# Relative products, evictions and rectifier reordered at the seam between two image pairs, and two banks of values moved to ScalarE alone

## The diff under test

R0, the first relative product of the next pair, moves from behind the first last-layer projection to right behind Q7, and waits for seven taken banks of queries in place of eight; R1 takes over the wait for all eight. Q4 and Q5 come before the rectifier step Y0, so that ScalarE evicts their banks first. The parts p0, p1, p2 each come a place earlier and p3 is done in the seam, with its copies issued by ScalarE there, where p3 and its copies had been in the first attention step. The value banks V6 and V7 are copied wholly by ScalarE; VectorE had copied half of each.

```diff
-               "P3 H2 V2 V3 H3 P4 V4 V5 H4 V6 V7 H5 M0 M1 H6 H7 Y0 Q4 Q5 Y1 Q6 M2 Q7 M3 Y2 B0 B1 B2 B3 F0 R0 p0 F1 R1 "
-               "p1 Y3 R2 p2 F2 R3 F3 R4")
+               "P3 H2 V2 V3 H3 P4 V4 V5 H4 V6 V7 H5 M0 M1 H6 H7 Q4 Q5 Y0 Y1 Q6 M2 Q7 R0 M3 Y2 B0 B1 B2 B3 "
+               "p0 F0 R1 p1 Y3 F1 R2 p2 F2 R3 p3 F3 R4")
...
+V_DVE = 6
 PARTS_AT = 0
-PARTS_DONE = 3
+PARTS_DONE = 4
...
                 if k == NB:
                     pe.wait_ge(v_act.sem, v_act.at(it, NW // 4))
-                    pe.wait_ge(v_dve.sem, v_dve.at(it, NW // 4))
+                    pe.wait_ge(v_dve.sem, v_dve.of(it, lt, V_DVE))
...
             if job == "R":
                 if k == 0:
+                    pe.wait_ge(q_taken.sem, q_taken.of(it, lt, CH * NB - 1))
+                if k == 1:
                     pe.wait_ge(q_taken.sem, q_taken.of(it, lt, CH * NB))
                     pe.wait_ge(k_taken.sem, k_taken.of(it, lt, CH * NB))
...
                 act.wait_ge(v_ready.sem, v_ready.at(it, k + 1))
-                for h2 in range(2):
-                    dst, src = v_views(lt, k, 0, h2)
-                    last = nc.scalar.activation(dst, src, ACT.Copy)
+                for w2 in range(1 if lt is None or k < V_DVE else 2):
+                    for h2 in range(2):
+                        dst, src = v_views(lt, k, w2, h2)
+                        last = nc.scalar.activation(dst, src, ACT.Copy)
...
-            if job == "p" and k == 1:
-                act_parts(act, lt, 1, 0)
+            if job == "p" and k in (1, 3):
+                act_parts(act, lt, 1, k // 2)
...
-                if lt is not None and n == PARTS_AT:
-                    act_parts(act, lt, 1, 1)
...
-            if job == "V":
+            if job == "V" and (lt is None or k < V_DVE):
                 dve.wait_ge(v_ready.sem, v_ready.at(it, k + 1))
```

More of the change, by code:

```diff
@@ L270, in build @@
         v_act = signal("v_act", NW // 4)
-        v_dve = signal("v_dve", NW // 4)
+        v_dve = signal("v_dve", V_DVE, NW // 4)
         parts_ready = signal("parts_ready", 2 * CH)
@@ L387, in build @@
         block = ctx.enter_context(nc.Block())
-        OWN0, OWN_GN, OWN_START, OWN1, OWN3 = 43, 7, 7, 48, 12
+        OWN0, OWN_GN, OWN_START, OWN1, OWN3 = 43, 7, 8, 48, 12
         OWN_ROW = 8
@@ L454, in pe_start @@
                     pe.wait_ge(v_act.sem, v_act.at(it, k - 3))
-                    pe.wait_ge(v_dve.sem, v_dve.at(it, k - 3))
+                    pe.wait_ge(v_dve.sem, v_dve.of(it, lt, k - 3))
                 w, cols = (wvc, 2 * HP * DC) if lt is None else (wv, 2 * HP * DH)
@@ L632, in pe_attention @@
                 pe.wait_ge(v_act.sem, v_act.at(it, NW // 4))
-                pe.wait_ge(v_dve.sem, v_dve.at(it, NW // 4))
+                pe.wait_ge(v_dve.sem, v_dve.of(it, lt, NW // 4))
             else:
```

## What the kernel has to compute

```python
x = x + _L0_conv_ref(_gn(x), ...)                  # 16 images of 32 x 32 tokens, 128 channels
t = _to_tokens(x)
t = t + _L1_attn_ref(_ln_t(t), ...)                # four layers of helper(), float32
t = t + _L1_ffn_ref(_ln_t(t), ...)

def _swin(x, Wqkv, Wout, bout, Wrel, rcb, rpb, pos):     # 8 heads of 32, windows of 64 tokens
    qkv = (x @ Wqkv.T).reshape(b, n, HEADS, DKEY, 3)
    q, k, v = ...
    rel_k = (pos @ Wrel.T).reshape(2 * WIN - 1, HEADS, DKEY).transpose(1, 0, 2)
    content = jnp.einsum('bhwtd,bhwsd->bhwts', q + rcb, k) * DKEY ** (-0.5)
    rel_logits = jnp.einsum('bhwtd,hpd->bhwtp', q + rpb, rel_k)
    attn = jax.nn.softmax(content + _rel_shift(rel_logits), axis=-1)
    out = jnp.einsum('bhwts,bhwsd->bhwtd', attn, v)
    return out @ Wout.T + bout

def helper(x, i):
    x = x + _swin(_ln(x, ln1g[i], ln1b[i]), ...)
    h = _ln(x, ln2g[i], ln2b[i]) @ W1[i].T + b1[i]
    h = jax.nn.relu(_dwconv(h, Wdw[i], bdw[i]))          # width 3 along the tokens
    return x + h @ W2[i].T + b2[i]
```

## The kernel as it stood

| | |
|---|---|
| median of 3 runs | 4918.0 us (4914.52 to 4923.77) |
| the profiled execution | 4920.59 us, span 4918.8 us |
| TensorE matmuls busy | 4399.6 us (89%) |
| VectorE busy | 3684.5 us (75%) |
| ScalarE busy | 2131.2 us (43%) |
| GpSimd busy | 949.7 us (19%) |
| the chain of work that ended last, by engine | PE 56%, DVE 19%, ACT 10%, issue 9% |

### One profiled run, no edit

The page is one execution under the profiler, slowest core; times in us unless marked ns, Lnnn a source line. Parts: engine busy times, 40 slices in busy tenths (PEclk is TensorE's granted clock), DMA queues, the critical chain, the costliest instruction groups (busy, mean ns, idle before and its releaser), DMA issues.

```text
span 4918.8 us, 167454 instructions
## 1 busy us (share of the span) xinstructions
PE 4399.6 (89%) x69572; PEld 3527.6 (72%) x69572; DVE 3684.5 (75%) x8857; ACT 2131.2 (43%) x3774; POOL 949.7 (19%) x1221
## 2 busy tenths in 40 slices
PE   7999799999988999999889999999898999999687
PEld 5777577777776777777767777777677777777465
DVE  7888677777767777777777777777778777777456
ACT  3333344444444444444444444444444434444333
POOL 4444111111111111111111111111111111111355
PEclk9999799999999999999989999999999999999799
DMA  2222211111111111111211111111122222222253
GB/s 66 69 69 72 60 46 46 46 46 46 46 52 49 42 49 46 46 45 46 52 38 37 43 51 49 47 49 49 26 63 56 58 62 62 54 62 70 58 145 90
DMA packets 401315, 271.04 MB, mean 55 GB/s; under 512 B 20381, under 2 KB 382613, under 8 KB 400629
## 3 DMA queue, kind: packets, MB, share of 16 engines
q1 hardware_dynamic: 380149, 194.00, 14.6%
q10 hardware_dynamic: 20480, 67.13, 5.6%
HBM read 125.01 MB, written 68.94 MB: 39 GB/s over the span
## 4 chain that ended last, share of the span: by engine, by line
PE 56%; DVE 19%; ACT 10%; issue 9%; SPq 2%; DMA 1%; POOL 1%; ACTq 1%; DVEq 0%; POOLq 0%
PE ps L547 11%; PE ps L599 6%; PE ps L624 6%; PE ps L611 5%; PE ps L497 5%; PE ps L583 5%; PE ps L529 4%; DVE Vd L1113 4%; ACT qf L846 3%; PE ps L563 3%; ACT kT L856 2%; PE ps L442 2%; PE ps L752 2%; PE ps L471 2%; DVE QC L1136 1%
## 5 line engine op out<-in xcount | busy, mean ns | idle before, releaser
L1155 DVE TENSOR_REDUCE mx<-ps 128x8 f32<-128x512 f32 x640 | 439.2, 686 | 494.2 <-PE ps L599 446.7
L547 PE MATMUL ps<-QA,RA 128*128 128x32 bf16 x8192 | 676.6, 177 | 73.1 <-ACT relT L883 24.1
L547 PEld LDWEIGHTS ps<-QA,RA 128*128 128x128 bf16 x8192 | 628.7, 96 | 106.9 <-issue 42.4
L547 PE MATMUL ps<-QC,RC 128*128 128x32 bf16 x8192 | 670.7, 177 | 8.1 <-issue 8.1
L547 PE MATMUL ps<-QA,RB 128*128 128x32 bf16 x8192 | 670.9, 177 | 3.8 <-issue 3.7
L547 PEld LDWEIGHTS ps<-QA,RB 128*128 128x128 bf16 x8192 | 630.1, 96 | 12.4 <-issue 11.0
L547 PEld LDWEIGHTS ps<-QC,RC 128*128 128x128 bf16 x8192 | 627.8, 96 | 5.1 <-issue 5.1
L1411 POOL TENSOR_SCALAR rstd<-mv 128x4 f32<-128x4 f32 x320 | 84.4, 264 | 2782.1 <-DVE mv L1041 2536.9
L923 ACT ACTIVATE PT<-ps 128x512 f32<-128x512 f32 x640 | 381.4, 596 | 518.8 <-PE ps L611 518.6
L624 PE MATMUL ps<-Vd,PT 128*64 128x66 f32 (+1 forms) x10240 | 448.2, 232 | 25.6 <-DVE osb L1172 23.2
L1159 DVE TENSOR_TENSOR S<-ps,mx 128x512 f32<-128x512 f32 x640 | 442.5, 691 | 21.9
(11 more groups left out here) (176 smaller groups left out, 9268.7 us busy)
## 6 DMA issues: line engine op xcount, KB each, us to landing
xs<-a_scr SPq DMA_DIRECT2D x64, 512.0 KB, 6.3
xr<-a_scr SPq DMA_DIRECT2D x64, 512.0 KB, 6.5
a_scr<-xr SPq DMA_DIRECT2D x48, 512.0 KB
t_scr<-xr SPq DMA_DIRECT2D x32, 512.0 KB, 4.0
QC<-QA ACTq DMA_DIRECT2D x64, 256.0 KB, 3.7
QA<-QA ACTq DMA_DIRECT2D x64, 256.0 KB, 3.4
QC<-kE ACTq DMA_DIRECT2D x64, 256.0 KB, 3.6
QA<-kE ACTq DMA_DIRECT2D x64, 256.0 KB, 5.2
```

Source lines behind the costliest of these rows:

```text
L547: last = nc.tensor.matmul(dst, r[:, hp, 2 * (WIN - 1 - t):2 * (2 * WIN - 1 - t)], q[:, hp // 2, hp % 2, t, :], start=i == 0, stop=i == 2, ...
L1155: own.made(nc.vector.tensor_reduce(mx[:, n % 2, :], bank, AX_X, ALU.max))
```

## On the chip

Change in run time: -2.6%.

The changed kernel takes 4796.62 us (median of 4 runs, 4785.4 to 4801.56) against 4920.89 us before (4914.52 to 4941.61): a ratio of 0.9737, 95% interval 0.9703 to 0.9771. That ratio is worth 129 us; the two medians lie 124 us apart. The forecast was 4831 us, and the time is in its range; the gain is nearly half as large again as the 87 us that its sum gave.

The account below looks back on a forecast made before the run. TensorE was taken to set the seam's end, held by VectorE's value copies and ScalarE's late evictions. Terms 0.6 + 0.9 + 1.3 = 2.8 us a seam, times 31 seams, gave 87 us: 4831 us expected, between 4788 and 4888 us.

Parts of the forecast that it names:

- TensorE sets the end in the seam, and orders of work hold it: In the seam: TensorE sets the end but is held twice, before Q4 by VectorE's value copies, then by ScalarE's late evictions.
- R0 fills its own 1.05 us of waiting, with the early evictions 1.3 us a seam: After Q7: R0 fills the 1.05 us in which TensorE waited; overlapping with the early evictions, 1.3 us counted for both.
- Evicting Q4 and Q5 ahead of the rectifier gets its 1.06 us out of the way: ScalarE in the seam: evicting Q4 and Q5 first takes the rectifier's 1.06 us out of the way; within the shared 1.3 us.
- Of the 1.94 us of waiting for the values 0.6 us are won: Before Q4: four copies go from VectorE to ScalarE, delaying hidden-layer evictions; 0.6 us of 1.94 us idle counted as won.
- The shorter gap leaves the clock up, 0.9 us a seam: Behind Q4's idle time: a shorter gap should keep TensorE's clock up, up to 1.5 us, of which 0.9 us counted.
- p3 and its copies leave the attention: nothing counted: First attention steps: p3 and its copies leave, but TensorE is little held by them there, so nothing counted.
- ScalarE's extra copies make a seam 1 us longer and the kernel 4950 us: Strongest opposing case: ScalarE's 1.56 us more paces the seam, early R0 delays the final residual; 4950 us; 6% for slower.

## Review

### Why the prediction came out in range and still missed where the time was

The main cause of the 129 us is the order of the seam's tail. With only the relative products and last projections reordered (R0 right behind Q7, F1 between R1 and R2), the kernel took 4857.86 us, a ratio of 0.9874, so 62 us of the gain; with only this order put back in the changed kernel it took 4828.69 us, and 41 us were lost. Which of the two moves does how much was not separated. The second cause is p3, a step that splits the queries into bf16 parts: with only p3 and its copies moved from the attention into the seam the kernel took 4888.91 us, 34 us less. Both together, with the values halved and the rectifier step first as before, are worth 110 us (4813.23 us), near their sum of 96 us, given intervals of about 11 us each. The values and the early evictions of Q4 and Q5 add the last 20 us, which the intervals barely tell from nothing.

- **"TensorE sets the end in the seam, and orders of work hold it": right.** 79.2 us of the shorter span are its idle time and 46.7 us its busy time, most of that at a better clock.
- **"R0 fills its own 1.05 us of waiting, with the early evictions 1.3 us a seam": the term was mis-sized, and its reason is not where the time was.** The reordered tail alone gave 62 us over 31 seams, 2.0 us each. R0's wait for the queries' evictions is still there: 26.9 us in all before, 16.7 us with the tail alone, 26.2 us in the changed kernel. The new order removes what the forecast did not price: the third projection waited for a rectifier step that stood behind an eviction and two DMA issues on ScalarE (22.2 us in all before, 4.1 us after), and the third relative product waited in each seam for the second's eviction from the one shared bank (0.69 us each, gone from 24 seams). Strict alternation hides both there. From Q4 to the end of R4 a seam fell from 25.84 to 23.24 us. In the last layer's seven seams R0's early place costs instead: its eviction waits for an addition on VectorE, and the next product with it, 14.5 us in all.
- **"Evicting Q4 and Q5 ahead of the rectifier gets its 1.06 us out of the way": it does not, beside the moved values.** With the rectifier step put back ahead of them the kernel took 4769.82 us, 27 us faster than the full change. The seam up to R0 is as long with the step put back as without (46.11 and 46.14 us), so the early evictions bring nothing there. With the values halved, as the kernel before has them, they do: the stage from Q4 to R0 is 8.78 us with the early evictions and 9.51 us without. Most of the 27 us lie in the attention, where the clock was low for less time; why is not shown.
- **"Of the 1.94 us of waiting for the values 0.6 us are won": right in kind, too large.** ScalarE's extra copies delay the hidden layer's last product: 2.33 us idle there in place of 0.66 and 1.94 us at two places. From the transposes to Q4 the seam is 37.6 us in place of 37.9 us, so 0.3 us. With the values halved again, everything else changed, the kernel took 4794.39 us, no different from the full change.
- **"The shorter gap leaves the clock up, 0.9 us a seam": the gap is not shorter but longer, so the reason failed.** After the same 2.33 us the granted clock was 0.69 over the next 3.3 us in one seam and 1.00 in another. At this place it fell in 20 of 31 seams before and in 16 after. The total at 1.2 GHz fell from 489.4 to 418.0 us and TensorE's busy time by 46.7 us, or 1.5 us a seam, but little of it is here: 17 of the 71 us lie between the gap and the first relative product or last projection, 27 us in the tail (30.7 to 3.4 us) and 7 us in the attention behind the seam. The last 20 us lie outside these stretches, where the kernels built differ by up to 24 us among themselves. With the values alone moved the mean granted clock was 0.949, as before. So this term came out on the right side by luck. The Trainium skill, "TensorE: Matmul & The Clock Gate", section "What's actually happening", says that the chip looks at activity on a schedule of its own, so that one kernel meets it at differing phases; the two seams agree with that.
- **"p3 and its copies leave the attention: nothing counted": wrong.** It is 34 us alone, and 31 us come back when it alone is put back (4827.9 us). TensorE's idle time that names no releaser, at the scores and relative products, was 58.0 us before and is 32.3 us after, and in every kernel built it followed p3's place. The forecast had put the term at nothing because it saw TensorE "little held" there; this idle time names no engine.
- **"ScalarE's extra copies make a seam 1 us longer and the kernel 4950 us": did not happen.** The copies did delay the hidden layer's last product, but Q4 no longer waited for VectorE behind it, and with the values alone moved the kernel was 35 us faster.

So the time lay in the range although single terms did not hold, and that is in part luck: the sum put 19 us on the values' wait, where 0.3 us a seam or 9 us were had, 28 us on a clock gain for a reason that failed, and 40 us on R0 and the early evictions together, where the reordered tail alone gave 62 us. The 34 us of p3 were not in it at all.

The traces point to what the idle time without a releaser is. In the two kernels compared there are 60 such waits of over 0.3 us at the scores and relative products, 87.6 of the 90.3 us. Each of the 60 ends 1.22 to 1.65 us after a 16 KB packet on the DMA queue for instructions has ended, and only 11% of all matmuls of these products start that far (1.2 to 1.7 us) behind such a packet. Over all ten kernels it is 278 of 279 waits, at 1.18 to 1.68 us. So TensorE most likely waits for its own instructions. That is inferred from the times; no run varied how the instructions are fetched. It was not p3's copies (256 KB each) that blocked TensorE in the seam read before the change: their last packet ended at 2196.6 us and the wait began at 2200.0 us. Why the instructions come late more often with p3 in the attention stays open, and so does whether VectorE's 2.28 us subtraction or the copies matter.

The values are worth 35 us alone, 43 us beside the new tail and p3 with the rectifier step first, and nothing with Q4 and Q5 first. TensorE's waits for the queries' evictions, with the new tail and p3, are 47.8 us with neither of the two, and 24.3 to 26.2 us with either or both, so one of them is enough.

### What to carry to other kernels

Where two kinds of work on one engine each need the other engines to clear something behind them, alternate them strictly; look along the helper engine's queue for what stands ahead of the eviction that is waited for, and at what else uses the buffer that it writes. Price every piece that a change moves, also one that seems to wait for nothing: idle time without a releaser is still idle time, and sorting several kernels by one edit at a time showed what it belonged to. When two edits aim at the same wait, build all four combinations: an edit that is worth nothing beside another can be worth much without it. A wait taken from one engine by giving its work to another should be followed to the next product in the queue before it is counted as won.

### What was not expected of the hardware

Nearly equal idle times (2.27 to 2.34 us at the same place) were followed by a fall of the clock in 15 of 30 seams of the changed kernel and by none in the others; the last seam, with 2.56 us, makes it 16 of 31. A pair in the first half of the layers in which the clock stayed up throughout took 114.5 to 115.7 us, one with only this fall 116.8 to 117.4 us. So comparing two orders by one seam each can mislead by 1.5 us or more.

Waits in the middle of a run of 48 matmuls, with no semaphore between them, reached 3.0 us before and 2.3 us after. The weight loads of the kernel before show it:

```profile
2199.86 0.10 PEld L547 LDWEIGHTS ps<-QA,RA 128*128 128x128 bf16 x1
2202.18 0.10 PEld L547 LDWEIGHTS ps<-QA,RB 128*128 128x128 bf16 x1 [2.23 <-issue]
```

and the stretch around it, in the order PE, PEld, DVE, ACT, POOL, granted clock, DMA share and GB/s:

```profile
2200.00:2204.00 4.00, 1.85 (x16) 1.57 (x13) 1.42 (x4) 0.60 (x1) 0.00 (x0) 0.81 0.91 232
```

TensorE is busy 1.85 of 4 us, and the clock falls behind it. The DMA engines were near fully busy here, but that is not what it takes: another such wait of the same kernel has no transfer in it at all.

```profile
2717.43 0.19 PE L547 MATMUL ps<-QC,RC 128*128 128x32 bf16 x1 [1.39 <-issue]
...
2715.90:2717.30 1.40, 0.14 (x6) 0.04 (x2) 1.01 (x3) 0.00 (x0) 0.00 (x0) 1.00 0.00 0
```

What both have is one packet of the instruction queue just ahead of them (queue: packets, MB, share; from 2199.6 to 2200.9 us, and the same row from 2714.8 to 2716.0 us):

```profile
q8 instruction: 1, 0.02, 5.7%
```

The first packet ended at 2200.84 us and TensorE went on at 2202.18 us; the second ended at 2715.97 us and TensorE went on at 2717.43 us. The packets of this queue took 0.9 to 1.8 us, 1.1 us in the median.
